# Two gather loops on GpSimd: the wait on VectorE's products from eight chunks back to four

## What was changed

Both source gathers wait for the products of the chunk four back, where they waited for those of the chunk eight back. Tiles, slots, counts of instructions and the order on each engine stay.

```diff
             def gather0(v, total):
                 if not inside(v, total):
                     return
-                if v.past(8):
-
-                    wait(LA["m"], v.num - 7)
+                if v.past(4):
+
+                    wait(LA["m"], v.num - 3)
                 if v.place == 0:
                     wait(LA["ix"][v.sslot], v.sup_round(16))
...
             def gather1(v, total):
                 if not inside(v, total):
                     return
-                if v.past(8):
-
-                    wait(LB["m"], v.num - 7)
+                if v.past(4):
+
+                    wait(LB["m"], v.num - 3)
                 if v.place == 0:
                     wait(LB["ix"][v.sslot], v.sup_round(16))
```

## What the kernel has to compute

```python
# layer 0, per edge
msg_s = (s_n @ Ws_src)[src] + (s_n @ Ws_dst)[dst]
msg_v = einsum(v_n, Wv_src)[src] + einsum(v_n, Wv_dst)[dst]
m1_s, m1_v = _cg_tp(msg_s, msg_v, y0, y1, ...)      # products with rbf @ W_rbf and rsh
...                                                 # attention, values, sums by dst
# layer 1, per edge
w = silu(edge_scalars @ fc_w1 * _inv(R)) @ fc_w2 * _inv(FC_HID)
es = h_s[edge_src]
ev = h_v[edge_src]
m_s1 = w1 * es * e0
...                                                 # four more products
agg_s = segment_sum(mid_s, edge_dst) * inv_nn
agg_v = segment_sum(mid_v, edge_dst) * inv_nn
```

## Where the time went without the edit

| quantity | before |
|---|---|
| time, median of 3 runs | 4388.08 us (4382.64 to 4390.38) |
| profiled execution: its time, its span | 4382.33 us, 4379.4 us |
| busy DVE, PE, POOL, ACT (share of the span) | 86%, 82%, 62%, 68% |
| L705, `src_tab` gather on POOL: count, mean of one | 784, 1047 ns |
| L716, `dst_tab` gather on POOL: count, mean of one | 784, 1229 ns |
| L780, `hid_tab` gather on POOL: count, mean of one | 784, 1051 ns |
| L757, accumulating DMA on POOL: count, mean of one | 49, 849 ns |

### Its profile

The page is one execution under the profiler, slowest core; times in us unless marked ns, Lnnn a source line. Parts: engine busy times, 40 slices in busy tenths (PEclk is TensorE's granted clock), DMA queues, the critical chain, the costliest instruction groups (busy, mean ns, idle before and its releaser), DMA issues. The chain is left out here.

```text
span 4379.4 us, 96179 instructions
## 1 busy us (share of the span) xinstructions
PE 3601.5 (82%) x21340; PEld 2707.2 (62%) x21340; DVE 3787.6 (86%) x13065; ACT 2958.6 (68%) x10700; POOL 2702.2 (62%) x2464
## 2 busy tenths in 40 slices
PE   3688888888888888888888874775699999999995
PEld 2577777777777777777777774664333333333334
DVE  6688998989989988988989987885589999999995
ACT  0578887878878877878878871111177777777873
POOL 0577776677767777777777730110077777777771
PEclk9999999999999999999999997997599999999997
DMA  4333332223322322322323325884033333333433
GB/s 147 96 86 84 83 81 79 81 81 83 83 80 80 83 81 79 83 80 80 81 81 81 83 57 144 215 216 118 21 94 91 93 95 94 94 92 92 94 94 92
DMA packets 299184, 410.89 MB, mean 94 GB/s; under 512 B 98132, under 2 KB 234324, under 8 KB 298868
## 3 DMA queue, kind: packets, MB, share of 16 engines
q0 software_dynamic: 127008, 208.99, 20.9%
q1 hardware_dynamic: 172116, 201.26, 14.9%
HBM read 309.09 MB, written 100.94 MB: 94 GB/s over the span
## 5 line engine op out<-in xcount | busy, mean ns | idle before, releaser
L705 POOL DMA_INDIRECT ACC<-src_tab,idx x784 | 820.6, 1047 | 550.1 <-DMA idx<-in_idx_line 329.4
L716 POOL DMA_INDIRECT SC<-dst_tab,idx x784 | 963.8, 1229 | 238.9 <-issue 229.1
L780 POOL DMA_INDIRECT ACC<-hid_tab,idx x784 | 823.6, 1051 | 408.9 <-issue 230.7
L830 PE MATMUL TR<-ident,M 128*128 128x128 f32 x4704 | 664.8, 278 | 358.9 <-issue 304.7
L830 PEld LDWEIGHTS TR<-ident,M 128*128 128x128 f32 x4704 | 527.4, 142 | 485.3 <-issue 477.2
L1023 ACT ACTIVATE MT<-TR 128x768 f32<-128x768 f32 x784 | 630.6, 804 | 64.2 <-PE TR L830 38.0
L1012 ACT ACTIVATE ACC<-W,ACC 128x64 f32<-128x64 f32 x2352 | 579.6, 337 | 0.0
L879 PE MATMUL HP<-w_hv,MT 128*128 128x128 f32 x3136 | 525.7, 290 | 0.0
L854 PE MATMUL E<-w_mv,MT 128*128 128x128 f32 x3136 | 502.2, 285 | 0.0
L854 PEld LDWEIGHTS E<-w_mv,MT 128*128 128x128 f32 x3136 | 465.0, 202 | 0.0
L1147 ACT ACTIVATE ACC<-TR,y 128x128 f32<-128x128 f32 (+1 forms) x1568 | 418.9, 552 | 9.4 <-PE TR L952 9.4
(11 more groups left out here) (227 smaller groups left out, 8081.7 us busy)
## 6 DMA issues: line engine op xcount, KB each, us to landing
h_tab<-ACC SPq DMA_DIRECT2D x392, 160.0 KB
SC<-h_tab SPq DMA_DIRECT2D x98, 640.0 KB, 4.2
ACC<-in_e64T SPq DMA_DIRECT2D x98, 256.0 KB
ACC<-src_tab,idx POOLq DMA_INDIRECT x784
SC<-dst_tab,idx POOLq DMA_INDIRECT x784
ACC<-hid_tab,idx POOLq DMA_INDIRECT x784, 4.5
agg_tab<-ACC POOLq DMA_DIRECT2D x49, 240.0 KB
rbf<-in_rbf_line SPq DMA_DIRECT2D x98, 64.0 KB
```

Source lines behind the costliest of these rows:

```text
L705: pool.indirect_dma_start(gat0[:, v.slot8, g, :], None, src_tab.ap(), bass.IndirectOffsetOnAxis(ap=idx[:, v.sslot, c:c + 1], axis=0))\
L716: pool.indirect_dma_start(gatd[:, v.slot8, g, :], None, dst_tab.ap(), bass.IndirectOffsetOnAxis(ap=idx[:, v.sslot, c:c + 1], axis=0))\
L780: pool.indirect_dma_start(gat1[:, v.slot8, g, :], None, hid_tab.ap(), bass.IndirectOffsetOnAxis(ap=idx[:, v.sslot, c:c + 1], axis=0))\
L830: ins = nc.tensor.transpose(to[:, b * G + g, :], Mt[:, g, lo:lo + w], ident[:, :])
```

## On the chip

The edit hardly moved the run time (+0.15%).

The kernel with the change takes 4391.96 us (median of 32 runs, 4379.27 to 4405.17), the kernel before 4385.28 us in the same comparison (33 runs, 4377.26 to 4393.38). The ratio is 1.0015, 95% interval 1.0009 to 1.0020: about 6.7 us more, with a range of 3.9 to 8.8 us. The profiled execution took 4392.83 us, its span is 4391.2 us.

The account below looks back on a forecast made before the run. The prediction took VectorE, waiting for TensorE's E, to pace layer 0 (no change) and GpSimd to bound layer 1, where a third of 18 us of holding is lost: 4388 + 6 = 4394 us, range 4377 to 4418.

Parts of the forecast that it names:

- layer 0 at no change: Layer 0: VectorE, held by TensorE's E, sets the pace and GpSimd has time left, so the change costs nothing there.
- the loss in layer 1: Layer 1: holding GpSimd at the products costs 6 us, a third of 18 us of holding.
- the bound: Layer 1: GpSimd is the bound, two gathers with two gaps making 2.7 us, about VectorE's own pace.
- the sum that gave 6 us: Layer 1: 18 us of holding over 49 windows, of which an estimated third is lost.
- the `dst_tab` gathers would still come in time: Layer 0: destination gathers start some 13 us before need; two pairs take 5.7 us, landing up to 6.1 us.
- Two of eight gathers held, 0.36 us in each of 49 windows, 18 us in all: Layer 1: of eight gathers around one at 3825.84 us, two would be held, together about 0.36 us; 18 us over 49 windows.
- A third of the holding is lost: Layer 1: part of the 18 us costs nothing; a third is lost where VectorE later catches up and waits.
- GpSimd is held only when it is ahead: Layer 1: the reason given why part of the 18 us of holding costs nothing.

## Afterwards

### Why the prediction was right, and which of its terms were mis-sized

The forecast was 4394 us, 6 us over the 4388.08 us given, with layer 0 at no change and the loss in layer 1. Measured were 6.7 us more (4391.96 against 4385.28 us, ratio 1.0015, interval 1.0009 to 1.0020). The direction, the bound and the layer hold up as far as the runs go; the sum that gave 6 us does not.

**Main cause.** In layer 1 GpSimd is the bound: its gathers follow each other with 0.30 us between them nearly from the first to the last, and the limit of four makes it stand still where it did not before. With the limit of four in layer 1 alone the kernel took 6.5 us more (4384.39 against 4377.86 us, ratio 1.0009, interval 1.0000 to 1.0018); with it in layer 0 alone 2.1 us (ratio 1.0005, interval 0.9995 to 1.0014), which is not told from nothing. That time lost by GpSimd in layer 1 reaches the end was shown by enlarging it: a limit of two for chunks 2 to 15 alone, eight afterwards, left GpSimd idle in layer 1 for 267.1 us, against 244.6 us on the mean of three traces in which the products hold nothing, 22.5 us more; the kernel took 22.5 us more. With the limit of four throughout layer 1 it is idle for 247.6 and 246.8 us. So the traces show 2.6 us of the 6.7 us as standing still of GpSimd; where the rest is lost they do not show.

The Trainium skill, in "Perfetto Trace Analysis", section "What 'DMA-bound' means", says that a DMA-bound kernel can be bound on the sequencer of the engine that issues the DMAs, whose track is then solid DMA slices. The trace agrees: 784 gathers of 1047 ns with 0.30 us between them, and 9.4 us of holding by the products in 1.1 ms.

**Layer 0 at no change: not contradicted.** The forecast was that the `dst_tab` gathers would still come in time: some 13 us before the need, less 5.7 us of issue and up to 6.1 us of landing. After the change the products hold GpSimd for 512.2 us there. From the end of those products to the addition that reads the rows the trace shows 12.8 us (median); the second `dst_tab` gather of the chunk starts 8.1 us before that addition (median), and VectorE waits for these rows no more than before, 29.8 us in three waits. A cost of layer 0 of up to 0.14% is not excluded.

**"Two of eight gathers held, 0.36 us in each of 49 windows, 18 us in all": too large.** It was drawn from one stretch of 28 us around 3815 us, and one window was not the layer. Two in each window are 98 gathers that start before the products four back have ended; the three traces without the limit hold 8, 2 and 6 of them (of the 376 from chunk 16 on). The single hold was put too small, for a held gather starts 0.79 us after the products' end at the soonest. Three traces with four for the later chunks show what is left: from chunk 16 on, GpSimd's gaps before gathers are longer than 0.30 us by 2.4, 1.2 and 1.4 us in all, not by 18 us.

**"A third of the holding is lost": too small.** The reason given was that GpSimd is held only when it is ahead. But it does not get lost time back, as the run with the limit of two shows: 22.5 us of standing still, 22.5 us of time. With four for the later chunks alone the kernel took 4.7 us more (4384.01 against 4379.33 us, ratio 1.0013, interval 1.0004 to 1.0022); with six for them, a limit that never binds, it took 0.6 us less (ratio 0.9999, interval 0.9989 to 1.0008). That is more than the whole holding seen in a trace, not a third of it. One term was about ten times too large and the other three times too small. That their product, 6 us, lies so near the measured 6.7 us is luck: with the terms as the traces show them, the start of layer 1 included, the sum would have been some 3 us.

**A term that was missing: the start of layer 1.** The change holds GpSimd there for 5.79 and 1.39 us, until VectorE has its first products. Before, it stood still for 5.67 us a little later, at the first accumulating DMA. The gather of chunk 14, the first behind that DMA, starts 44.8 and 45.3 us after the first gather in the two traces with four, and 42.9 to 44.4 us after it in five with eight: 1.6 us later on the mean, about as much as the five differ among themselves.

**Why so little, for a lead cut by half.** The lead allowed was eight chunks, the lead used about three: GpSimd's own pace keeps it there, with gaps of 0.30 us between gathers and no time to get further ahead. With three for the later chunks the kernel took 137 us more (4516.47 against 4379.33 us).

**What stays open.** The trace of the kernel with four for the later chunks alone shows about 1 us of holds, and it was its fastest execution; where the slower ones lose the 4.7 us was not seen. How the 6.7 us divide between the two layers is not settled either: the intervals of the two runs with one layer changed overlap.

### What to carry to other kernels

A limit on how far an engine runs ahead showed no cost here as long as it was above the lead that the engine really used (six, with a lead of three): read that lead from the starts of the issuing engine and the ends of the consumer, over the whole stage and in more than one trace, and mind the start of the stage by itself. An engine that never pauses hands its holds on to the end, as the 22.5 us at the start of layer 1 show. A view that names the releaser can leave short holds under "issue", so look for gaps that are longer than the usual one. When a change of a few us is at stake, one trace before and one after can blame the wrong stage; an unchanged stage in the traces of other variants shows how far it moves by itself.

### What the runs showed of the hardware

The number of falls of TensorE's clock in layer 0, with that layer's code and instructions unchanged, went from 31 to 37 between traces, and its length from 2453.4 to 2465.6 us with it. At the turn of the loop the same matmuls ran at 1.2 or at 2.4 GHz (0.77 or 0.45 us) after pauses of TensorE that hardly differed (1.05 and 0.98 us); in the second case the fall came one stage later.

The gathers of layer 0 became shorter when the products paced them: `dst_tab` from 1229 to 1003 ns, `src_tab` from 1047 to 988 ns on the mean. With layer 0 alone changed they took 999 and 990 ns; in the five other traces with the limit of eight there, 1065 to 1166 and 1011 to 1032 ns, so that part of the first difference is spread between executions. GpSimd's busy time fell by 226 us (2702.2 to 2475.7 us). No gain of that reached the end (layer 0 took 2459.3 us before, 2459.7 us with it alone changed), since GpSimd isn't what layer 0 waits for. The cause is open.

Where the limit held a gather of the kernel after, it started 0.79 us after the end of VectorE's products at the soonest, in both layers.
